# Attention of four heads at a time: V projected for eight heads, outputs divided and added for four query tiles together, relative products stored by partition

### What is the reference?

```python
q = heads(layernorm(x) @ Wq.T + bq);  k = heads(ctx @ Wk.T + bk);  v = heads(ctx @ Wv.T + bv)
QEr = einsum('bhsd,ld->bhsl', q, Er)
Srel = skew(QEr)                       # row s is shifted by 511 - s
attn = (einsum('bhsd,bhtd->bhst', q, k) + Srel) / sqrt(16)
attn = softmax(where(causal, attn, -inf))
x = x + tanh(g_xattn) * merge_heads(attn @ v)
x = x + tanh(g_ffn) * mixture_of_experts(layernorm(x))   # 8 experts, top 2, and a shared one
```

### What does the change do?

V is projected and evicted for eight heads at once, in every second stage, so V has twice the heads and pM is filled whole. pO keeps the four query tiles of a stage in its four column blocks, and the copy to oT, the transposes back, the reciprocal, the division and the addition to X are done once in a stage, in unit 0 of the next, for all four tiles, instead of once in a unit. The products with Er lie in DRAM with all four heads of a partition's row one behind the other, so that the store writes, and the skewed load reads, one contiguous stretch for each partition. At the end of each unit VectorE waits for the sums of that unit. Before the loop TensorE fills pO by twelve products. The loops were hinted before and stay so.

```diff
-        V = [sb(f"V{i}", [P, TB, HS, VW]) for i in range(2)]
+        V = [sb(f"V{i}", [P, TB, 2 * HS, VW]) for i in range(2)]
-        oT = sb("oT", [P, P])
-        rsum = sb("rsum", [P, HS])
-        att = sb("att", [P, HS, DH])
+        oT = sb("oT", [P, TB, P])
+        rsum = sb("rsum", [P, TB * HS])
+        att = sb("att", [P, TB, HS, DH])
-        rel = [[nc.dram_tensor(f"rel{c}_{i}", [HS, P, WIDTH[i]], F32) for i in range(TB)]
+        rel = [[nc.dram_tensor(f"rel{c}_{i}", [P, HS * WIDTH[i]], F32) for i in range(TB)]
                for c in range(2)]
         def tasks(c, i):
+            if i == 3 and c % 2 == 0:
+                return []
...
-                sp.dma_start(rel[c % 2][i][:].rearrange("h p w -> p h w"), E[i][:]).then_inc(e_dram[n % 2], 16)
+                sp.dma_start(rel[c % 2][i][:], E[i][:].rearrange("p h w -> p (h w)")).then_inc(e_dram[n % 2], 16)
...
-                w, d = WIDTH[i], rel[c % 2][i][:]
+                w, d = HS * WIDTH[i], rel[c % 2][i][:]
...
-                src = bass.AP(tensor=d.tensor, offset=d.offset + P - 1, ap=[[w - 1, P], [P * w, HS], [1, w]])
-                sp.dma_start(R[i][:], src).then_inc(r_in[i], 16)
+                src = bass.AP(tensor=d.tensor, offset=d.offset + P - 1, ap=[[w - 1, P], [1, w]])
+                sp.dma_start(R[i][:].rearrange("p h w -> p (h w)"), src).then_inc(r_in[i], 16)
...
                 if w == "v":
-                    out = V[c % 2][:, :, :, 0:DH]
-                    bias = bv[:, HS * DH * c:HS * DH * (c + 1)].rearrange("p (t h d) -> p t h d", t=1, h=HS)
+                    out = V[c // 2][:, :, :, 0:DH]
+                    bias = bv[:, HS * DH * c:HS * DH * (c + 2)].rearrange("p (t h d) -> p t h d", t=1, h=2 * HS)
...
             def copy_o(b, n):
                 dve.wait_ge(av, ended(b, n))
-                nc.vector.tensor_copy(oT[:], pO[:, 0:P]).then_inc(o_out, 1)
+                nc.vector.tensor_copy(oT[:], pO[:].rearrange("p (t q) -> p t q", t=TB)).then_inc(o_out, 1)
...
-            def invert(b, n, turn="o"):
-                dve.wait_ge(t_mm, turned(b, n, turn) + 1)
-                nc.vector.reciprocal(rsum[:], by_query(n, turn)[:, :, DH]).then_inc(inv_done, 1)
+            def invert(b, c, turn="o"):
+                dve.wait_ge(t_mm, turned(b, TB * c, turn) + 1)
+                nc.vector.reciprocal(rsum[:], by_query(TB * c, turn)[:, :, DH]).then_inc(inv_done, 1)
...
-                        if h == 1:
+                        if h == 1 and i == 0:
                             copy_o(b, n - 1)
                         copy_t(b, n, h)
-                        if h == QUERY:
-                            invert(b, n)
-                        if h == QUERY + 1:
-                            add(b, n)
+                        if h == QUERY and i == 0:
+                            invert(b, c)
+                        if h == QUERY + 1 and i == 0:
+                            add(b, c)
...
-                        if h == 2 and i == 3:
+                        if h == 2 and i == 3 and c % 2:
                             evict("v", (c + 1) % STAGES, number(b, c, 3, "v"))
...
-                        if h == QUERY:
-                            divide(b, n)
+                        if h == QUERY and i == 0:
+                            divide(b, c)
...
+                    dve.wait_ge(av, ended(b, n - 1))
...
             def values(c, tiles):
-                n = HS * DH
+                n = 2 * HS * DH
+                at = c // 2 * n
                 for t4 in tiles:
                     for k in range(KD):
                         last = nc.tensor.matmul(pM[:, t4 * n:(t4 + 1) * n], ctxT[:, k, t4 * P:(t4 + 1) * P],
-                                                wvT[:, k, c * n:(c + 1) * n], start=(k == 0), stop=(k == KD - 1))
+                                                wvT[:, k, at:at + n], start=(k == 0), stop=(k == KD - 1))
...
-            def by_query(b, n, turn="o"):
-
-                pe.wait_ge(t_out, turned(b, n, turn) + 1)
-                pe.wait_ge(o_out, ended(b, n - 1) + 1)
-                nc.tensor.transpose(place(n, turn)[:, 0, :], oT[:], ident[:]).then_inc(t_mm, 1)
+            def by_query(b, c, turn="o"):
+
+                pe.wait_ge(t_out, turned(b, TB * c, turn) + COPIED - 2)
+                pe.wait_ge(o_out, finished(b, c - 1) + 1)
+                for t in range(TB):
+                    last = nc.tensor.transpose(place(TB * c, turn)[:, t, :], oT[:, t, :], ident[:])
+                last.then_inc(t_mm, 1)
 
             def sums(b, n):
 
                 c, i = n % UNITS // TB, n % TB
-                pe.wait_ge(t_out, turned(b, n, HS - 1) + 3)
-                pe.wait_ge(o_out, ended(b, n - 1) + 1)
+                pe.wait_ge(t_out, turned(b, n, HS - 1) + COPIED)
+                if i == 0:
+                    pe.wait_ge(o_out, finished(b, n // TB - 1) + 1)
...
-                        last = nc.tensor.matmul(pO[ROWS * h:ROWS * (h + 1), 0:P], V[c % 2][:, j, h, :], PT[n % 2][:, h, j, :],
+                        last = nc.tensor.matmul(pO[ROWS * h:ROWS * (h + 1), i * P:(i + 1) * P], V[c // 2][:, j, c % 2 * HS + h, :], PT[n % 2][:, h, j, :],
                                                 start=(j == 0), stop=(j == i))
...
-            pe.sem_inc(t_mm, TURNS)
+            pe.wait_ge(t_out, 3)
+            for i in range(TB - 1):
+                for h in range(HS):
+                    nc.tensor.matmul(pO[ROWS * h:ROWS * (h + 1), i * P:(i + 1) * P], V[1][:, 0, HS + h, :], PT[1][:, h, 0, :],
+                                     start=True, stop=True)
             with nc.Fori(0, BATCH, engines=[mybir.EngineType.PE], hint_back_edge=True) as b:
...
-                        if h == QUERY:
-                            by_query(b, n)
+                        if h == QUERY and i == 0:
+                            by_query(b, c)
```

More of the change, by code:

```diff
@@ L176, in attention @@
         PRE = 3 + 1 + 9
-        PER = 16
+        PER = 14
         def tasks(c, i):
+            if i == 3 and c % 2 == 0:
+                return []
             if i:
@@ L189, in parts, with finished @@
                 blocks = {"k": ([0, 1], [2, 3], [], []), "v": ([], [0, 1], [2, 3], []), "q": ([0], [1], [2], [3])}
-                w = tasks(c, i)[0]
-                return [(w, blocks[w][h])] if blocks[w][h] else []
+                return [(w, blocks[w][h]) for w in tasks(c, i) if blocks[w][h]]
             return [(w, range(TB)) for w in tasks(c, i) if int(w[-1]) == h - 1]
         QUERY = 2
[L198 to L201, removed]
+        COPIED = 4
+        TURNS = UNITS * HS + STAGES
+        assert TURNS % 2 == 0 and UNITS % 2 == 0
         def turned(b, n, h):
-            return TURNS * (UNITS * b + n + 1) + TURN[h]
+            before = HS * n + (n + TB - 1) // TB
+            if h == "o":
+                return TURNS * b + before + QUERY + 1
+            return TURNS * b + before + h + (n % TB == 0 and h > QUERY)
         def place(n, h):
             return pT[turned(0, n, h) % 2]
+        def finished(b, c):
+            return STAGES * b + c + 2
         def ended(b, n):
@@ L465, in evict @@
                 if w == "v":
-                    out = V[c % 2][:, :, :, 0:DH]
-                    bias = bv[:, HS * DH * c:HS * DH * (c + 1)].rearrange("p (t h d) -> p t h d", t=1, h=HS)
+                    out = V[c // 2][:, :, :, 0:DH]
+                    bias = bv[:, HS * DH * c:HS * DH * (c + 2)].rearrange("p (t h d) -> p t h d", t=1, h=2 * HS)
                     nc.vector.tensor_tensor(
-                        out, pM[:, 0:TB * HS * DH].rearrange("p (t h d) -> p t h d", t=TB, h=HS),
-                        bias.broadcast_to([P, TB, HS, DH]), ALU.add).then_inc(misc_out, 1)
+                        out, pM[:].rearrange("p (t h d) -> p t h d", t=TB, h=2 * HS),
+                        bias.broadcast_to([P, TB, 2 * HS, DH]), ALU.add).then_inc(misc_out, 1)
                 else:
@@ L496, in copy_o @@
                 dve.wait_ge(av, ended(b, n))
-                nc.vector.tensor_copy(oT[:], pO[:, 0:P]).then_inc(o_out, 1)
+                nc.vector.tensor_copy(oT[:], pO[:].rearrange("p (t q) -> p t q", t=TB)).then_inc(o_out, 1)
             def by_query(n, turn):
-                return place(n, turn)[:, 0, :].rearrange("p (h d) -> p h d", h=HS)
-            def invert(b, n, turn="o"):
-                dve.wait_ge(t_mm, turned(b, n, turn) + 1)
-                nc.vector.reciprocal(rsum[:], by_query(n, turn)[:, :, DH]).then_inc(inv_done, 1)
@@ L508, in divide @@
[L508 to L512, removed]
-                                        ALU.mult).then_inc(t_out, 1)
[L515 to L519, removed]
+                return place(n, turn).rearrange("p t (h d) -> p (t h) d", h=HS)
@@ new lines, in invert, with divide @@
+            def invert(b, c, turn="o"):
+                dve.wait_ge(t_mm, turned(b, TB * c, turn) + 1)
+                nc.vector.reciprocal(rsum[:], by_query(TB * c, turn)[:, :, DH]).then_inc(inv_done, 1)
```

(18 more changed lines are left out.)

### What did one profiled run look like?

How to read it: one execution, slowest core, us unless ns; L and a number is a source line. 1 busy time by engine, 2 the same in 40 slices (tenths; PEclk the granted TensorE clock), 3 DMA queues, 4 the chain that set the end, 5 groups by cost and what they waited for, 6 DMA issues and landing times. The chain is left out here.

```text
span 1391.0 us, 33992 instructions
## 1 busy us (share of the span) xinstructions
PE 1245.6 (90%) x8515; PEld 864.8 (62%) x8516; DVE 1088.3 (78%) x3360; ACT 852.3 (61%) x1851; POOL 496.8 (36%) x610
## 2 busy tenths in 40 slices
PE   4599999999999999999999577998999999999995
PEld 2378777787777777777777344444555555555552
DVE  4488888888888888888888546687887777777774
ACT  1789888898888988889888434343223333333332
POOL 2223333333333333333333010578703344333333
PEclk9699999999999999999999899999999999999998
DMA  6558787877878778787787855335743333333332
GB/s 171 175 176 257 247 259 223 256 250 241 259 224 264 245 241 254 226 272 239 241 253 227 252 184 158 96 126 131 274 77 61 57 53 57 57 53 57 56 53 30
DMA packets 211326, 244.45 MB, mean 176 GB/s; under 512 B 25176, under 2 KB 171360, under 8 KB 211264
## 3 DMA queue, kind: packets, MB, share of 16 engines
q1 hardware_dynamic: 193280, 210.18, 49.5%
q0 software_dynamic: 17984, 33.67, 11.1%
HBM read 128.62 MB, written 115.18 MB: 175 GB/s over the span
## 5 line engine op out<-in xcount | busy, mean ns | idle before, releaser
L1456 PE MATMUL ph<-W,xT 128*128 (+1 forms) x824 | 390.3, 596 | 0.0
L371 ACT ACTIVATE S<-S,low 128x128 f32<-128x128 f32 (+3 forms) x515 | 288.4, 561 | 47.3 <-DVE low L486 36.1
L493 DVE COPY PT<-pT 128x384 f32<-128x384 f32 (+3 forms) x512 | 249.5, 487 | 37.2 <-PE pT L651 31.4
L651 PE MATMUL pT<-ident,S 128*128 128x128 f32 x1280 | 239.6, 285 | 17.0 <-DVE att L511 11.0
L486 DVE CUSTOM_DVE_ANT_0 S<-pK,R 128x128 f32<-128x128 f32 (+3 forms) x516 | 246.9, 479 | 3.8 <-PE pK L644 1.1
L366 ACT ACTIVATE E<-pE 128x128 f32<-128x128 f32 (+3 forms) x532 | 227.6, 430 | 31.8 <-PE pE L639 29.1
L311 POOL TENSOR_SCALAR_AFFINE_SELECT R<-R 128x512 f32<-128x512 f32 x130 | 82.8, 637 | 372.2 <-DMA R<-rel 371.5
L639 PE MATMUL pE<-er,qz 128*128 128x128 f32 (+3 forms) x532 | 178.9, 340 | 38.1 <-ACT E L366 30.9
L1456 PEld LDWEIGHTS ph<-W,xT 128*128 128x128 f32 x824 | 141.7, 192 | 100.2 <-issue 100.1
L644 PE MATMUL pK<-kz,qz 128*128 128x128 f32 (+3 forms) x516 | 202.9, 394 | 0.3 <-DVE low L486 0.3
L651 PEld LDWEIGHTS pT<-ident,S 128*128 128x128 f32 x1280 | 148.2, 144 | 76.2 <-DVE att L511 29.0
(11 more groups left out here) (165 smaller groups left out, 1965.7 us busy)
## 6 DMA issues: line engine op xcount, KB each, us to landing
rel<-E SPq DMA_DIRECT2D x33, 1024.0 KB, 4.9
R<-rel SPq DMA_DIRECT2D x33, 1024.0 KB, 6.2
rel<-E SPq DMA_DIRECT2D x33, 768.0 KB, 4.1
R<-rel SPq DMA_DIRECT2D x33, 768.0 KB, 6.8
rel<-E SPq DMA_DIRECT2D x33, 512.0 KB, 4.3
R<-rel SPq DMA_DIRECT2D x33, 512.0 KB, 5.1
scratch<-in_L_ffn_w_dram SPq DMA_DIRECT2D x40, 256.0 KB, 3.6
xrow<-slot_rows SPq DMA_DIRECT2D x71, 128.0 KB, 2.0
```

The lines of the kernel that those rows point to most:

```text
L371: nc.scalar.activation(s, s, ACT.Exp, bias=low[i][:, h:h + 1], scale=-1.0).then_inc(expd, 1)
L493: nc.vector.tensor_copy(PT[n % 2][:, h, 0:i + 1, :], place(n, h)[:, 0:i + 1, :]).then_inc(t_out, 1)
L651: last = nc.tensor.transpose(place(n, h)[:, j, :], S[i][:, h, j * P:(j + 1) * P], ident[:])
L1456: return nc.tensor.matmul(ph[k][:], xT[k][:, c, :], W13[:, e, c, at:at + F2], start=(c == 0), stop=(c == KD - 1))
```

### How fast was the old version?

| quantity | value |
|---|---|
| time, median of 3 runs | 1393.54 us (1393.46 to 1393.62) |
| profiled execution, its own time | 1392.57 us |
| its span in the trace | 1391.0 us |
| PE busy over the span | 1245.6 us (90%) |
| DVE busy | 1088.3 us (78%) |
| ACT busy | 852.3 us (61%) |
| POOL busy | 496.8 us (36%) |
| DMA, mean rate | 176 GB/s |

### What happened to the run time?

Slower: a run takes 1.9% more time than it did.

The changed kernel takes 1418.6 us (median; 1413.2 to 1425.5) against 1393.5 us: a ratio of 1.0187, 95% interval 1.0141 to 1.0232. It is 25 us slower, where 46 us faster was forecast.

What follows compares the result with a forecast made beforehand. TensorE, busiest at 92.0 to 93.8 us in 100, was taken to bound the loop: 32 stages times 1.58 us give 51, less perhaps 3 and 2, about 46 us saved. Predicted 1347 us, range 1322 to 1376.

Steps and rivals of the forecast that it cites:

- 1.58 us of TensorE's work and waiting in each of 32 stages: In the loop: TensorE saves 0.88 us on V, 0.36 on transposes of oT and 0.34 of idle time, 51 us in all.
- 0.152 was assumed: V's projection on TensorE: a matmul twice as wide should cost 0.152 us, as in the 128-column projection.
- the 0.88 us a stage put on V: V's projection on TensorE: 2.10 us a stage should become 1.22, with wider matmuls every second stage, saving 0.88.
- 0.36 for the transposes: Transposes of oT on TensorE: four lone ones at 0.278 us become four in a row at 0.187, saving 0.36 a stage.
- 0.34 for the waits: TensorE's 4.1 us idle before transposes of S, mostly on the division, comes once instead of four times: 0.34 saved a stage.
- the losing case: Unit 0: both pT buffers wait on a burst of copy, transposes and division, 2.2 us a stage, 1413 us; slower: 0.06.
- 3 us on filling pO before the loop and on the work behind it: Outside the loop: filling pO before it and the larger tail behind it cost perhaps 3 us.
- 2 us on ScalarE: ScalarE in the loop, unchanged and needing about 19.5 us a stage, may keep 2 us of the saving.
- the layout in DRAM is worth nothing: DMA in the loop, at 0.76 to 0.79, has room, so nothing was counted for the new layout.

### Why was the prediction wrong?

The forecast was 1347 us, 46 us faster; measured were 1418.6 us, 25 us slower. The main cause lies in none of the work that was changed. The change shortened VectorE's program and moved its loop, and at the loop's back edge VectorE now stood still for 2.6 to 2.7 us in each batch in place of 0.5, with no wait for another engine on record. With 40 fillers (instructions that only count up an unused semaphore) once in VectorE's program, ahead of the loop and where VectorE is idle anyway, the changed kernel took 1398.4 us and its pause was 0.5 us again, so 20 of the 25 us went. With 27 fillers and nothing else the kernel before took 1427.1 us, with a pause of 2.8 to 2.9 us.

**The loop's back edge was not looked at.** The forecast took the loop's hint as unchanged, and the hint was. But the change shortened VectorE's loop from 569 to 469 instructions. In the trace packets of 8192 bytes of instructions come 123 to 140 places apart in the later part of the loop, before the change and after; in the kernel before the last one of a batch came 96 to 100 places ahead of the branch, in the changed kernel with 40 fillers 49 or 50, and in both the next batch began at once. Where none came so late in the loop (139 to 143 places ahead after the change, 129 to 132 in the kernel before with 27 fillers), one came 0.8 to 1.1 us behind the branch, and the first instruction followed 2.6 us or more behind it. What is shown is that the place decides; by what mechanism it does is open, and only these two moves were run. The Trainium skill's page "Runtime: NRT & Kernel Launch", section "Instruction fetch mechanics", states that a taken branch whose target is not held forces a fetch of the target before execution goes on. The trace of the changed kernel fits this, with the packet behind the branch and the 2.27 us of idle time put down to "issue" ahead of the batch's first copy. That page of the Trainium skill speaks of refills in blocks of 16 KiB; each packet in VectorE's loop has 8192 bytes, and the measured size is the one that the count of places goes by.

**What the pause cost.** The pauses were 2.2 us longer in each of 7 batches, 15 us. The first of a batch's four stages, which starts at the edge, took 24.0 to 24.1 us against 22.3 with the fillers where TensorE kept its full clock of 2.4 GHz: 1.7 us more, 12 us in all, so a part of the pause was hidden. TensorE was kept waiting behind the edge, twice for 1.1 to 1.3 us (0.5 and 0.8 us with the fillers), and behind four of the seven edges its clock then fell to 1.2 GHz: for 3.4 us three times, which cost 1.4 us each, and once for 6.8 us, which cost 2.4. There was no such clock drop in the loop before the change, and none with the fillers. The two parts make 18.7 us in the profiled executions; most of the rest lies ahead of the loop's first exponential, which started 2.1 us later than with the fillers.

**TensorE's busy time was taken for the time of the loop.** The forecast added up 1.58 us of TensorE's work and waiting in each of 32 stages, because TensorE was busy 92 to 94% of the loop. The busy times were right: V went from 18.9 to 8.8 us in 200 us, 0.138 us for a wide matmul (8.8 us for 64) where 0.152 was assumed. Their worth was wrong, and this step would have failed without the pause too. With V left out of the loop altogether, 2.1 us of TensorE in each stage, the kernel took 1392.2 us, no different from before; a batch free of clock drops was 0.9 us shorter in place of 8.4. With V for eight heads and the new DRAM layout alone it took 1398.0 us, 0.32% slower than before (0.17 to 0.46%): the 0.88 us a stage put on V came to nothing, and a batch free of clock drops was 0.3 us longer. Nor was it ScalarE, at 87 to 88%: with one of its two evictions of q left out of each stage, 0.57 us, the kernel took 1390.5 us, and with that eviction and V's work both left out 1392.7. Much of what TensorE was spared it spent waiting: its idle time before the transposes of S, which the forecast had fall from 4.1 us to a quarter in 200 us, rose to 10.2 with V for eight heads and the layout alone, and was 10.7 after the whole change. Which waits close the round of the kernel before, no run has settled; VectorE, busy 85 to 86% of the loop, was not relieved in it by itself.

**The group of four tiles was named as the way to lose, and mis-sized.** The change copies, transposes, divides and adds the outputs of four query tiles at once, in the first unit of the next stage. That does hold up TensorE there, whose next transposes wait for a 512-column copy, for four transposes, 16 reciprocals and a division of 256 columns, one after the other. The forecast booked 0.70 us a stage as saved by it (0.36 for the transposes, 0.34 for the waits), and put 2.2 us of new stall a stage on it as the losing case, 1413 us. That 1413 lies near the measured 1418.6 is chance, as 20 of the lost 25 us came from the back edge. With V for eight heads and the layout alone the kernel took 1398.0 us, and with the group of four tiles added, and the pause away, 1398.4: the grouping saved nothing, and a batch free of clock drops took 88.1 us against 87.6, 0.13 us more a stage. With the group made as small as for one tile it took 1377.0 us, 21 us less or 0.67 us a stage; this prices the work of three more tiles where it stands. The operations do cost less in busy time (0.69 us for one copy in place of four of 0.29). That other work hid them in the four units, and that they are waited for in the one, would explain why this bought nothing, but no run took them out of the kernel before. Nor is it settled why the change is still 0.42% slower (0.25 to 0.59%) with the pause away; V and the layout alone are 0.32% slower already.

**The forecast's small terms.** It put 3 us on filling pO before the loop and on the work behind it, and 2 us on ScalarE. The first exponential of the loop starts 1.6 us later after the change, but with the fillers, and the same filling of pO, it starts 0.5 us earlier than before; and what follows the loop's last exponential is 1.4 us shorter in the profiled execution. So no run shows the 3 us, and none shows the 2. That the layout in DRAM is worth nothing was not run by itself; the DMA share, 0.76 to 0.79 before, was 0.69 to 0.70 after, and none of the waits of VectorE in the loop that the profile names was for a DMA.

### What carries over to other kernels?

When a change alters the number of instructions in or ahead of a loop, look at each engine's first instruction behind the back edge: idle time put down to "issue" there can be a cost of where the code lies, as here, and a few fillers in a place where the engine is idle anyway show it, and here removed it. Do not price saved work by the busiest engine's share, not at 93%, while it still waits for others in each unit; leave the work out once, and the run says what it is worth at most. Fewer and larger operations can be cheaper in busy time and yet buy nothing where two engines hand a buffer back and forth, so look for where the group will stand, and not only for how long it takes.

### What did the hardware show unexpectedly?

- The same loop of 469 instructions on VectorE lost 2.6 to 2.7 us or 0.5 us at its back edge, depending on 40 instructions that ran once, more than 100 us before the first edge.
- TensorE's granted clock can fall in a loop when its work becomes less: with V left out, TensorE was busy 87 us in 100 in place of 93, and the clock was halved for 3.4 us six times in a loop where it had been whole. The busy share alone does not tell: the changed kernel with 40 fillers, at 86 to 88 us in 100, kept the whole clock through its loop.
